# Tokens behind attention tiled 28 x 128 instead of 32 x 112, and one flat order of words for all engines

### What does this kernel compute?

```python
def ln(x): return (x - x.mean(-1)) / sqrt(x.var(-1) + 1e-5)

def reference(x, ctx, g_xattn, g_ffn, wq, bq, wk, bk, wv, bv, wo, bo, router_w, w1, b1, w2, b2):
    # x (32, 112, 256), ctx (32, 375, 256), all float32
    q, k, v = ln(x) @ wq + bq, ctx @ wk + bk, ctx @ wv + bv         # 16 heads of 16
    a = softmax(q_h @ k_h.T / 4) @ v_h                              # per batch and head
    x = x + tanh(g_xattn) * (a @ wo + bo)
    t = ln(x).reshape(-1, 256)
    p = softmax(t @ router_w)                                       # 8 experts
    top = top_k(p, 2); top = top / top.sum(-1)
    ffn = (gelu(t @ w1 + b1) @ w2 + b2) * top.sum(-1)               # (3584, 256)
    return x + tanh(g_ffn) * ffn.reshape(32, 112, 256)
```

### What was edited?

The 3,584 tokens behind attention are read as 28 tiles of 128 and 14 groups of 256, across the borders of batches. `wo`, the residual, the second norm, the router and the feed-forward work on those tiles. ANT holds 256 columns and takes a batch in one or two pieces. The residual input is loaded a second time, in tiles of 128 (`tl`), and the output bias of attention is added in it (`xb`). The second bias is added by VectorE (`rw.8`) in every group, where GpSimd did it. The lists per batch index are replaced by one list of all words (`PROGRAM`), each with the number of its own batch, pair, tile or group; runs of gelu are cut by `st` words in many places. Counted in the diff, words with exp and words with gelu alternate in 40 runs of each.

```diff
-NG = NB // GB
+NP = NB // GB
+TILE = 128
+NT = NB * SQ // TILE
+NG = NT // 2
+GTOK = 2 * TILE
+XS = 3
+LASTG = NG - 1
...
-ORDER = [stages(text) for text in (
-    """st.5+1 dh.0+2 s.11+1 n2+1 dn.0+2 st.6+1 wo+1 x2n+2 st.7+1 s.12+1 st.8+1 dh.1+2 st.9+1 dn.1+2 kd.0+1
-       x2t s.13+1 st.10+1 s.14+1 kd.1+1 ql+1 k.0 k.1 s.15+1 st.11+1 lo.0 rt pv.0+1 pv.1+1 xn rx rw.0 rw.1
-       pv.2+1 mt cl+1 pv.3+1 rw.2 rw.3 s.0 up.0 m s.1 up.1 s.2 up.2 lo.1 s.3 au+1 up.3 s.4 up.4 lo.2 s.5
-       kd.0 up.5 s.6 lo.3 lo.4 up.6 s.7 xl n1 ct s.8 up.7 s.9 v.2+1 ct-1 st.0 s.10 st.1 kd.1 s.11 rw.4 v.0
-       s.12 lo.5 xt s.13 v.1 cl st.2 s.14 st.3 v.2 lo.6 rw.5 st.4 s.15 ol+1 rw.6 q.0 st.5 s.0-1 st.6 q.1""",
...
+PROGRAM = words("""
...
+   s.13@16 rw.1@5 st.5@15 s.14@16 v.0@18 s.15@16 rw.2@5 st.6@15 l1@10 s.0@17 k.0@19 st.7@15 s.1@17 mt@16 rw.3@5
+   pv.0@15 s.2@17 st.8@15 st.9@15 v.1@18 lo.2@5 s.3@17 k.1@19 s.4@17 st.10@15 kd.1@18 st.11@15 up.2@5 s.5@17 n1@14
+   pv.1@15 pv.2@15 s.6@17 up.3@5 up.4@5 s.7@17 up.5@5 n2@14 up.6@5 up.7@5 xt@9 v.2@18 s.8@17 st.0@16 rw.4@5 st.1@16
...
+def ant_parts(b):
+
+    first, parts = SQ * b % GTOK, []
+    if first + SQ <= GTOK:
+        return [(first, 0, SQ)]
+    return [(first, 0, GTOK - first), (0, GTOK - first, SQ)]
...
-        X1 = sb("X1", [SQ, 2, GB, D])
+        X1 = sb("X1", [TILE, XS, 2, D])
-        HG = sb("HG", [128, HR, TOK])
-        HT = [sb("HT_HI", [128, FC, TOK], F32R), sb("HT_LO", [128, FC, TOK], F32R)]
+        HG = sb("HG", [128, HR, GTOK])
+        HT = [sb("HT_HI", [128, FC, GTOK], F32R), sb("HT_LO", [128, FC, GTOK], F32R)]
...
+                if op == "tl":
+
+                    held(sp, sp_passed, (out_stored[n % XS], 16 * (n // XS)))
+                    if n == 2:
+                        sp.wait_ge(xn_done, 2 * GB)
+                    sp.dma_start(X1[:, n % XS, :, :], x_tokens[n]).then_inc(x1_loaded[n % XS], 16)
...
+                if op == "n2":
+
+                    act.wait_ge(an_turned, n + 1)
+                    freed = -(-(SQ * (n + 1) - GTOK) // TILE)
+                    if past(freed):
+                        act.wait_ge(wo_ready, freed)
+                    turned = TR[:, 0:DC * SQ].rearrange("p (c q) -> p c q", c=DC)
+                    for first, q, end in ant_parts(n):
+                        act.activation(ANT[:, :, first:first + end - q], turned[:, :, q:end], ACT.Copy).then_inc(ant_done, 1)
...
+                    if i == 8:
+                        dve.wait_ge(wt_done, n + 1)
+                        for t in range(2):
+                            rows = X1[:, n % XS, t, :]
+                            dve.scalar_tensor_tensor(out=rows, in0=B2[:, :], scalar=WT[:, t:t + 1], in1=rows,
+                                                     op0=ALU.mult, op1=ALU.add).then_inc(x1b_done, 1)
...
-                            mm = pe.matmul(P_BANK[p][0:SQ, 0:D], ANT[:, c, :], WO[:, c, :],
-                                           start=(c == 0), stop=(c == DC - 1))
+                        mm = pe.matmul(P_BANK[p][:, 0:D], ANT[:, c, t * TILE:(t + 1) * TILE], WO[:, c, :],
+                                       start=(c == 0), stop=(c == DC - 1))
...
-                        exact(P_BANK[p][:, 0:TOK], lambda part, c: W1[part][:, c, i * 128:(i + 1) * 128],
-                              lambda part, c: XT[part][:, c, :]).then_inc(up_ready, 1)
+                    exact(P_BANK[p][:, 0:GTOK], lambda part, c: W1[part][:, c, i * 128:(i + 1) * 128],
+                          lambda part, c: XT[part][:, c, :]).then_inc(up_ready, 1)
...
-                        mm = exact(P_BANK[p][0:SQ, 0:D], lambda part, c: HT[part][:, c, i * SQ:(i + 1) * SQ],
-                                   lambda part, c: W2[part][:, c, :],
-                                   range(0, FC // 2) if op == "dh" else range(FC // 2, FC), last=FC - 1)
+                    mm = exact(P_BANK[p][:, 0:D], lambda part, c: HT[part][:, c, i * TILE:(i + 1) * TILE],
+                               lambda part, c: W2[part][:, c, :],
+                               range(0, FC // 2) if op == "dh" else range(FC // 2, FC), last=FC - 1)
```

More of the change, by code:

```diff
@@ L81 @@
[L81 to L113, removed]
@@ L126, in bank_plan @@
+""")
 def bank_plan():
     plan, last, kept = {}, 1, {}
[L129 to L140, removed]
+    for word in PROGRAM:
+        op, i, _ = word
+        if op == "dn":
+            plan[word] = kept.pop(i)
+        elif op in ("k", "v", "q", "wo", "up", "dh"):
+            last = 1 - (next(iter(kept.values())) if len(kept) == 1 else last)
+            plan[word] = last
+            if op == "dh":
+                kept[i] = last
@@ L141, in bank_plan, with routed_before @@
     return plan
 BANKS = bank_plan()
[L147 to L169, removed]
+def routed_before():
+    plan, n = {}, 0
+    for word in PROGRAM:
+        plan[word] = n
+        n += word[0] == "rt"
+    return plan
@@ L172, in past @@
+ROUTED = routed_before()
+def ant_parts(b):
[3 more added lines that the diff above has]
+    return [(first, 0, GTOK - first), (0, GTOK - first, SQ)]
+ANT_PARTS = [0]
+for _b in range(NB):
+    ANT_PARTS.append(ANT_PARTS[-1] + len(ant_parts(_b)))
 def past(value):
@@ L210, in build @@
         BV = sb("BV", [KN, D])
-        BO = sb("BO", [SQ, D])
-        B2 = sb("B2", [SQ, D])
+        BO = sb("BO", [TILE, D])
+        B2 = sb("B2", [TILE, D])
         GATE = sb("GATE", [128, 2])
@@ L215, in build @@
         IDENT = sb("IDENT", [128, 128])
-        MHALF = sb("MHALF", [SQ, GB])
-        X = sb("X", [SQ, 4, GB, D])
+        MHALF = sb("MHALF", [TILE, GB])
+        X = sb("X", [SQ, GB, D])
         CTRAW = sb("CTRAW", [128, DC, SK])
@@ L243, in build @@
         AN = sb("AN", [SQ, 4, 4, DH])
-        ANT = sb("ANT", [128, DC, SQ])
-        X1 = sb("X1", [SQ, 2, GB, D])
[L248 to L251, removed]
-        HG = sb("HG", [128, HR, TOK])
-        HT = [sb("HT_HI", [128, FC, TOK], F32R), sb("HT_LO", [128, FC, TOK], F32R)]
[L254 to L262, removed]
+        ANT = sb("ANT", [128, DC, GTOK])
+        X1 = sb("X1", [TILE, XS, 2, D])
+        BST2 = sb("BST2", [TILE, 2, 6])
+        MV2 = sb("MV2", [TILE, 2, 2, 2])
+        VE2 = sb("VE2", [TILE, 2])
+        RSTD2 = sb("RSTD2", [TILE, 2])
+        HG = sb("HG", [128, HR, GTOK])
+        HT = [sb("HT_HI", [128, FC, GTOK], F32R), sb("HT_LO", [128, FC, GTOK], F32R)]
+        LG = sb("LG", [TILE, 2, NE])
+        SORTED = sb("SORTED", [TILE, 2, NE])
+        DIFF = sb("DIFF", [TILE, 2, NE])
+        ER = sb("ER", [TILE, 2, NE])
+        ZR = sb("ZR", [TILE, 4, 2])
+        PR = sb("PR", [TILE, 2, 2])
+        WN = sb("WN", [TILE, 2, 2])
+        WS = sb("WS", [TILE, 2])
+        WT = sb("WT", [TILE, 2])
         QD = nc.dram_tensor("q_parts", (2, 2, 64, DC * TOK), F32, kind="Internal").ap()
@@ L289, in build @@
         rest_loaded = sem("rest_loaded")
-        x_loaded = [sem("x_loaded0"), sem("x_loaded1")]
+        x_loaded = sem("x_loaded")
+        x_pair1_loaded = sem("x_pair1_loaded")
+        x1_loaded = [sem("x1_loaded0"), sem("x1_loaded1"), sem("x1_loaded2")]
         ct_loaded = sem("ct_loaded")
@@ L415, in build, with x_rows @@
         LOW_ON_DVE = ("wk", "wq")
+        x_tokens = x.rearrange("b q d -> (b q) d").rearrange("(g t p) d -> g p t d", t=2, p=TILE)
+        out_tokens = out.rearrange("b q d -> (b q) d").rearrange("(g t p) d -> g p t d", t=2, p=TILE)
+        def x_rows(p):
+            return X1[0:SQ, 2, :, :] if p == 1 else X[:, :, :]
         block = ctx.enter_context(nc.Block())
-        def run(engine, step):
-            for k in range(FIRST, LAST + 1):
-                step(At(0, k))
         @block.sync
@@ L535, in _, with rstd @@
+            for slot in range(XS):
+                sp.wait_ge(out_stored[slot], 16 * len(range(slot, NG, XS)))
         @block.gpsimd
         def _(pool):
-            latest = [(ident_done, 2)]
-            def rstd(mv, ve, res, ve_sem, res_sem, n):
+            latest = (ident_done, 2)
+            def rstd(mv, half, ve, res, ve_sem, res_sem, n):
                 pool.tensor_scalar(ve[:, :], mv[:, :, 1], EPS, None, ALU.add).then_inc(ve_sem, 1)
                 pool.wait_ge(ve_sem, n)
-                pool.tensor_tensor(res[:, :], ve[:, :], MHALF[:, :], ALU.pow).then_inc(res_sem, 1)
-                latest[0] = (res_sem, n)
@@ L735, in _ @@
-            run(act, step)
+            for word in PROGRAM:
+                op, i, n = word
+                bank = P_BANK[BANKS.get(word, 0)]
+                if op in SPLIT:
+                    raw_in, parts, loaded, split = SPLIT[op]
+                    act.wait_ge(loaded, 16)
+                    act.activation(parts[0][:, :, :], raw_in, ACT.Copy).then_inc(split, 1)
+                if op == "w":
+                    _, raw_in, high, _ = w_part(i)
+                    act.wait_ge(w_loaded, 16 * (i + 1))
+                    act.activation(high, raw_in, ACT.Copy).then_inc(w_split, 1)
+                if op == "ka":
```

(235 more changed lines are left out.)

1070 lines of the change are left out of this document (456 added, 614 removed).

### Where does the old version spend its time?

The page is one execution under the profiler, slowest core; times in us unless marked ns, Lnnn a source line. Parts: engine busy times, 40 slices in busy tenths (PEclk is TensorE's granted clock), DMA queues, the critical chain, the costliest instruction groups (busy, mean ns, idle before and its releaser), DMA issues.

```text
span 1105.9 us, 20672 instructions
## 1 busy us (share of the span) xinstructions
PE 1088.8 (98%) x7648; PEld 972.5 (88%) x7648; DVE 526.6 (48%) x1299; ACT 408.3 (37%) x797; POOL 329.7 (30%) x474
## 2 busy tenths in 40 slices
PE   5999999999999999999999999999999999999998
PEld 5787988989899898998989889898998989988888
DVE  5764554545445454454544545455454544544422
ACT  2243443423334243342433334234343333424332
POOL 3733521322323242241422404223132332212241
PEclk7555555555555555555555555555555555555555
DMA  6645231222312123131231403324122231200000
GB/s 189 187 124 140 78 99 31 74 69 74 99 52 71 52 74 99 52 95 28 74 98 52 117 14 83 82 64 110 42 61 70 74 99 52 63 24 10 2 10 17
DMA packets 47797, 80.27 MB, mean 73 GB/s; under 512 B 10997, under 2 KB 30802, under 8 KB 47698
## 3 DMA queue, kind: packets, MB, share of 16 engines
q1 hardware_dynamic: 47378, 78.18, 26.4%
q10 hardware_dynamic: 320, 0.77, 0.3%
HBM read 30.49 MB, written 11.01 MB: 38 GB/s over the span
## 4 chain that ended last, share of the span: by engine, by line
PE 97%; SPq 1%; DVE 1%; DMA 0%; POOL 0%; issue 0%; ACT 0%; POOLq 0%
PE P L951 48%; PE S L980 13%; PE OT L1010 12%; PE T L992 12%; PE P L1036 4%; PE TR L1019 2%; PE TR L1095 2%; PE TR L1026 1%; PE TR L1078 1%; PE TR L1063 1%; SPq L430 1%; PE TR L966 1%; DMA CTRAW<-in_ctxT 0%; DVE NEGM L783 0%; POOL CT_LO L591 0%
## 5 line engine op out<-in xcount | busy, mean ns | idle before, releaser
L783 DVE TENSOR_REDUCE NEGM<-S 112x1 f32<-112x375 f32 x512 | 272.3, 542 | 186.5 <-PE S L980 181.9
L703 ACT ACTIVATE PROBS<-T 125x448 f32<-125x448 f32 x384 | 204.2, 543 | 208.1 <-PE T L992 199.7
L980 PE MATMUL S<-KS,QS 96*112 96x376 f32 x512 | 239.6, 484 | 1.7 <-DVE NEGM L783 1.7
L992 PE MATMUL T<-QS,KS 98*125 98x224 f32 x768 | 209.1, 376 | 0.0
L992 PEld LDWEIGHTS T<-QS,KS 98*125 98x125 f32 x768 | 169.6, 244 | 22.9 <-issue 7.1
L1010 PE MATMUL OT<-PROBS,VA 125*17 125x112 f32 x3072 | 140.1, 364 | 0.0
L980 PEld LDWEIGHTS S<-KS,QS 96*112 96x112 f32 x512 | 118.3, 239 | 19.1 <-issue 10.2
L1010 PEld LDWEIGHTS OT<-PROBS,VA 125*17 125x17 f32 x3072 | 107.4, 128 | 21.0 <-issue 9.3
L606 POOL CAST HT_HI<-HG 128x224 fp32r<-128x224 f32 x124 | 45.9, 370 | 256.5 <-ACT HG L729 255.1
L729 ACT ACTIVATE HG<-P,B 128x224 f32<-128x224 f32 x128 | 57.3, 447 | 123.2 <-PE P L951 123.2
L951 PE MATMUL P<-W_HI,HT_LO 128*112 128x256 f32 x256 | 98.9, 386 | 0.0
(11 more groups left out here) (112 smaller groups left out, 1817.5 us busy)
## 6 DMA issues: line engine op xcount, KB each, us to landing
KS<-KHI SPq DMA_DIRECT2D x124, 188.0 KB, 3.0
KS<-KLO SPq DMA_DIRECT2D x128, 94.0 KB, 2.7
CTRAW<-in_ctxT SPq DMA_DIRECT2D x32, 375.0 KB, 3.3
QS<-q_parts SPq DMA_DIRECT2D x96, 112.0 KB, 3.1
X<-in_x SPq DMA_DIRECT2D x16, 224.0 KB, 3.6
q_parts<-QHI SPq DMA_DIRECT2D x32, 112.0 KB, 2.3
q_parts<-QLO SPq DMA_DIRECT2D x32, 112.0 KB, 2.3
out_y<-X SPq DMA_DIRECT2D x16, 224.0 KB, 3.5
```

The costliest lines, as they stand in the source:

```text
L703: act.activation(PT[0:KN, k, pp * 4 * SQ:(pp + 1) * 4 * SQ], T_BANK[i % 2][0:KN, 0:4 * SQ], ACT.Exp, scale=SCALE).then_inc(exp_done, 1)
L783: dve.tensor_reduce(NEGM[:, b.par, col:col + 1], S_BANK[i % 2][0:SQ, 0:SK], AX.X, ALU.max, negate=True).then_inc(max_done, 1)
L980: pe.matmul(S_BANK[i % 2][0:SQ, 0:SKP], QS[0:96, b.gpar, i % 2, i // 2, b.j * SQ:(b.j + 1) * SQ], KS[0:96, b.ring, i // 2, :], start=True, ...
L992: mm = pe.matmul(T_BANK[i % 2][0:KN, r * 2 * SQ:(r + 1) * 2 * SQ], KS[0:98, prv.ring, pair, k * KN:(k + 1) * KN], QS[0:98, prv.gpar, :, pa ...
```

### How long did it take before?

| what | value |
|---|---|
| time, median of 3 | 711.21 us (710.69 to 712.27) |
| span of the profiled execution, first to last instruction | 1105.9 us |
| mean granted TensorE clock in the profiled execution | 0.556 of full speed |
| TensorE matmul / weight load busy | 1088.8 us (98%) / 972.5 us (88%) |
| VectorE busy | 526.6 us (48%) |
| ScalarE busy | 408.3 us (37%) |
| GpSimd busy | 329.7 us (30%) |
| chain that ended last | PE 97%, of it the split products (line 951) 48% |

### What was predicted before the run?

TensorE was taken as the bound, its matmuls busy 1088.8 of 1105.9 us. Savings of 19, 8 and 4 us made 31, scaled by 0.643 to 20 us off 711; order and tables offset: 692 us, range 678 to 706.

### Did it help?

The kernel now needs 5.0% more time.

The changed kernel takes 747.57 us (745.42 to 750.6, four runs) against 710.95 us before (709.5 to 712.27): the ratio is 1.0498, 95% interval 1.0434 to 1.0562. It is slower by 37 us; 692 us was forecast.

The account below looks back on a forecast made before the run.

Parts of the forecast that it names:

- the work removed: TensorE: fewer matmuls in second product (19 us), up products (8), output projection, router and turned tiles (4); 20 us in timed runs.
- The estimate beside it: TensorE's whole work at full clock: 1088.8 x 0.556, about 605 us; the rest of 711 us waits or lower clock.
- I set a small gain of order against a small loss of tables: Flat list closes some waits around pairs and the start; about 63 us more table loads on ScalarE stay below TensorE's time.
- The rival that was named, table loads: 49 more loads on ScalarE each delay TensorE's next word half a microsecond net: 25 us, about 716 us; slower side 0.10.
- VectorE still has room: VectorE gains the bias work GpSimd loses, off TensorE's path; with 526.6 us busy of some 690 it has room.

### Why was the prediction wrong?

**The main cause.** The flat order of words feeds TensorE worse than the old lists did, and does so all through the repeating part. The changed kernel took 747.6 us (kernel before 711.0 us); its own code and tiles with the old order of words, the second bias placed three scores later, took 714.3 us (kernel before 711.7 us beside it). So of 5.0% that the change cost, 0.4% are left when the order alone is taken back. By the traces TensorE lost 115.5 us instead of 63 us (the span less each matmul's usual distance of starts: waits, and some time at a lower clock), 35 of the additional 52 us between 150 and 650 us, where the kernel before lost 11 us in all.

**What was right: the work removed.** The prediction took 31 us off TensorE at the profile's clock and scaled it to 20 us in the timed runs: 96 fewer matmuls in the second product, wider and fewer ones in the first, and some smaller products. The sum of the distances of starts fell from 654 to 633 us, 21 us. At full clock 256 columns cost 0.12 us and 224 cost 0.11 us, so most of it came from the second product (96 x 0.12 us = 11.5 us), about 4 us from the first (768 x 0.11 against 672 x 0.12 us), and the rest from 40 fewer small matmuls. The estimate beside it, that the whole work would take 605 us at full clock (busy time times 0.556), was too low: distances of starts fell from 0.20 us to 0.12 and 0.11 us only, and the work is 654 us.

**The step that failed: "I set a small gain of order against a small loss of tables".** The prediction held that the flat list would close some waits around pairs and at the start, and that this would about pay for the table loads. The order was not small and not a gain: it lost 35 us more in the repeating part, and the first 50 us lost 35.2 us instead of 29.9 us. This step rested on nothing in the rows: the trace showed what the old order did, not what the new one would. It showed TensorE 98% busy, its matmuls waiting 13.6 us in all and 6.5 us at the longest, but at 0.556 of the clock, where the other engines' work, about the same in us, had 1,106 us to fit into instead of 717. At full clock the old order still lost only 11 us in the 500 us of the repeating part. There, little was left for a new order to gain and much to lose; the other 52 us of its lost time stood at the start, up to 150 us, and at the end.

**The rival that was named, table loads, has the right side and the wrong mechanism.** It gave 716 us for some 50 additional loads of 1.283 us. The count was right: 80 loads instead of 32. But with gelu left out, so that all but one fall away, the changed kernel still took 741.8 us against 747.6 us, and the kernel before 709.8 us with the same edit against 713.7 us. By the ratios the loads make some 6 of the 37 us, with an uncertainty as large as that; ScalarE is not what TensorE mostly waits for.

**"VectorE still has room" is true of the sum and not of the moment.** The prediction gave VectorE the second bias because its busy time left room, and its busy time stayed at 511 us. But when the changed kernel's tiles were first run in the old order, the two additions of the second bias stood beside GpSimd's additions and lasted 2.44 us instead of 0.96 us, a row maximum came late, and a score waited 2.14 us, in six pairs of batches running. Moving that one word by three scores took the kernel from 742.4 to 714.3 us. The Trainium skill, "SBUF — State Buffer", section "SBUF: two separate sides", says that VectorE's operations with two SBUF inputs and GpSimd's share one pair of ports as an exclusive lock, and the other blocks for the whole instruction. This case's traces agree that the two hinder each other: the addition has two such inputs, and took up to 1,481 ns (median 1,036 ns) where it stood beside GpSimd's and 478 ns (median) where it did not. Whether one blocks the other for a whole instruction they do not settle. In the changed kernel itself its mean is 478 ns, so contention at this addition is no part of its loss.

**The start.** The changed kernel loses 14 us more in its first 150 us. Among them are its first scores, which run with nothing between them: one starts each 0.65 us, where in a full stream at full clock one costs 0.18 us, and the view names row maxima on VectorE as what each two of them wait for. The granted clock is 0.50 there, the lower of its two levels, 1.2 GHz. Over the first 50 us it is 0.80 (before: 0.86) and over the next 100 us 0.97 (before: 1.00), so some 6 of the 14 us, by an estimate from these shares, can be the clock. Timeline of TensorE at the first scores:

```profile
42.08 1.11 PE L1002 MATMUL S<-KS,QS 96*112 96x376 f32 x2 [0.19 <-DVE NEGM L812]
43.37 1.11 PE L1002 MATMUL S<-KS,QS 96*112 96x376 f32 x2 [0.18 <-DVE NEGM L812]
44.66 1.11 PE L1002 MATMUL S<-KS,QS 96*112 96x376 f32 x2 [0.18 <-DVE NEGM L812]
```

But with the old order up to score 10 of batch 5 and the flat list behind it the kernel took 749.4 us: it lost 10 us less in the first 50 us, 11 us more in the next 100, and 43 us in the repeating part, so a better start alone gave nothing back.

**What stays open.** Which words of the flat list do the harm in the repeating part was not separated. By the lists, the old order starts each pair's feed-forward behind score 0 of a batch; the flat list starts it at another place each time (behind score 1 of batch 12, score 3 of 14, score 5 of 16, score 7 of 19). No run tested whether that matters. The chain of work that ended last runs through SyncE's queue and its DMAs for 15% of the span instead of 2%, which would fit copies of K and Q that are issued too late. The waits hardly bear it out: of the 11.4 us that the matmuls' view counts in the repeating part, 1.7 us end with a copy into QS and 5.5 us with a row maximum. But this view does not hold waits that hide inside a modelled matmul, which are most of the 46.5 us, and for 11.7 us before the scores' weight loads it names no cause.

### What carries over to other kernels?

An order of instructions in which TensorE loses 11 us in 500 us is an asset that a new order must match first: change the tiles and keep the order, measure, and only then touch the order. Read such a profile at the clock of the timed runs: at 0.556 of it the other engines had half as much time again for the same work, and the trace could not show how little slack they have. When a word moves to another engine, look at what runs beside it at that moment, not at the engine's sum.

### What had not been expected of the hardware

The unchanged kernel can run an execution at a bit over half of TensorE's clock: its first profile had 1105.9 us at 0.556, and of thirteen timed runs of a later set one took 1113.41 us at 0.556 and one 753.75 us at 0.855, where the other eleven took 710.3 to 717.1 us. In the profiled one the granted clock was 0.55 in every stretch from 100 us to the end, with TensorE busy throughout; that is neither of the two levels (1.2 and 2.4 GHz) that the other traces show. At that clock 256 columns started 0.20 us apart, at full clock 0.12 us.

Waits of 1.5 us inside the repeating part can be followed by a short stretch at the lower level, 1.2 GHz: behind one at 473.20 us of the changed kernel, matmuls of 256 columns start 0.21 us apart.

```profile
473.20 0.51 PE L1002 MATMUL S<-KS,QS 96*112 96x376 f32 x1 [1.50 <-DVE NEGM L812]
473.51 0.41 PE L976 MATMUL P<-WV_HI,CT_HI 128*125 128x256 f32 x1
473.72 0.41 PE L976 MATMUL P<-WV_LO,CT_HI 128*125 128x256 f32 x1
```

It happened twice in these 500 us, with a granted clock of 0.83 in 10 us around each, which makes 3.4 us in all (0.17 x 10 us, twice). The kernel before shows the same once, behind a wait of 1.2 us at 635 us. So the clock makes some 2 of the 35 us that the changed kernel lost more there.
